# Gated cross-attention with a routed feed-forward: six expert tiles ahead of the last batch's routing

### What is the reference?

```python
# x (4, 256, 128), ctx (4, 256, 96), 8 heads of 64; 8 experts, 128 -> 512 -> 128
x = x + tanh(g_xattn) * (attention(layernorm(x), ctx, mask) @ W_o + b_o)
xn = layernorm(x)
e = argmax(softmax(xn @ Wr + br))               # one expert for each row
for i in range(8):
    xi = xn * (e == i)                          # other rows enter as zeros
    out += relu(xi @ W1[i] + b1[i]) @ W2[i] + b2[i]
x = x + tanh(g_ffn) * out
```

### Which lines change?

The first three batches' 768 rows are cut first: six full tiles are taken from the experts (each expert's full tiles, then the experts with the most rows over), and these six tiles run while the last batch is routed. The last batch's rows and what was left over form 11 more tiles, so 17 tiles in all. Batch 2 is projected, turned and routed in the two PSUM banks that hold the row maxima's scores, one to two pairs earlier, instead of in the shared bank. The buffer grows from 8 x 1024 + 128 to 8 x 1152 + 128 rows, so it takes 15 padding stores instead of 13. The last batch's bias is added on VectorE instead of by a product.

```diff
-    TILES = T // P + E - 1
-    ROWS = E * T + P
+    FULL = (B - 1) * S // P
+    LATE = max((T - full * P - (FULL - full) * -(-(((B - 1) * S) - full * P) // E) + E * (P - 1)) // P
+               for full in range(FULL + 1))
+    TILES = FULL + LATE
+    REGION = T + P
+    ROWS = E * REGION + P
...
         def h_bank(k, half):
-            return [bank_s2, bank_pv][half][k % 2]
+            return [bank_s2, bank_pv][half][k % 2] if k >= FULL else bank_s2[half]
+        def xs_bank(k):
+            return bank_s1[k % 2] if k >= FULL else bank_s1[0]
+        last_x1_banks = [bank_pv[0], bank_s1[1]]
+        last_logits_bank, last_rank_bank, left_bank = bank_s1[1], bank_pv[0], bank_pv[1]
...
# SyncE: the loads
             sp.wait_ge(s["tile_rows_ready"], 1)
+            start = tile_start(sp, 0)
+            sp.wait_ge(s["rows_sent"], 16 * last * IB)
+            load_tile(sp, 0, start)
+            for k in range(1, FULL):
+                load_tile(sp, k, tile_start(sp, k))
+            sp.wait_ge(s["tile_rows_ready"], 2)
+            start = tile_start(sp, FULL)
             sp.wait_ge(s["rows_sent"], 16 * NB)
...
# GpSimd
             for t in range(PAIRS):
+                if t == PAIRS - 2:
+                    norm(ahead)
                 add_key_blocks(t)
...
+                if t == PAIRS - 2:
+                    send(ahead - 1)
+            send(ahead)
...
-            send(last - 1)
+            for k in range(FULL):
+                pool.wait_ge(tile_loaded[k], 16)
...
# ScalarE
             def relu(k):
                 for half in range(2):
+                    if k == 0 and half == 1:
+                        keep_last_xnT()
...
# VectorE; cut_first_tiles is 8 small operations, place_first_tiles 8, cut 11, experts_of 3
+            place(ahead)
+            cut_first_tiles()
             normalise(PAIRS - 2)
-            place(last - 1)
+            place_first_tiles()
             normalise(PAIRS - 1)
+            experts_of(0, FULL)
... (last batch's residual, moments)
+            take_w1(0)
+            dve.wait_ge(s["c_ready"], 1)
+            dve.tensor_copy(c_x[:, :], bank_q[:, 0:D]).then_inc(s["c_kept"], 1)
... (last batch's normalised rows)
+            take_w1(1)
+            start_of_last()
+            take_w1(2)
... (last batch's logits to one-hot, both blocks in one)
+            finish(0)
... (last batch's slots)
             cut()
+            take_w1(3)
+            finish(1)
+            for a, z in ((2, FULL), (FULL, TILES)):
+                if a == FULL:
+                    dve.wait_ge(s["tile_sel_ready"], 2)
+                for k in range(a - 2 if a == FULL else a, z):
+                    if k + 2 < z:
+                        take_w1(k + 2)
+                    if k >= a:
+                        finish(k)
...
# TensorE
                 for part, do in parts.items():
                     do()
+                    if part == "scores" and t == PAIRS - 1:
+                        ahead_logits()
+                    if part == "attend" and t == PAIRS - 3:
+                        project_ahead()
+                    if part == "attend" and t == PAIRS - 2:
+                        turn_ahead_xn()
+                    if part == "attend" and t == PAIRS - 1:
+                        ahead_rank()
...
-            misc(TAIL[0])
+            others_sums()
... (last batch's projection)
-            others_sums()
-            for step in (turn_block, logits_block, rank_block):
-                for i in range(IB):
-                    step(i)
-            misc(TAIL[1])
-            for _ in range(KEEP_WARM // 2):
-                pe.matmul(bank_s2[1][:, P:2 * P], first_rows[:, :], first_rows[:, :], start=True, stop=True)
-            for _ in range(KEEP_WARM):
-                pe.matmul(bank_s2[1][:, P:2 * P], ident[:, :], ident[:, :], start=True, stop=True)
+            for k in range(2):
+                turn_xs(k)
+            up(0)
+            for i in range(IB):
+                turn_block(i)
+            up(1)
+            turn_xs(2)
+            last_logits()
             pe.wait_ge(s["tile_sel_ready"], 1)
+            down(0)
+            up(2)
+            turn_xs(3)
+            last_rank()
+            down(1)
+            for k in range(2, FULL):
+                if k + 1 < FULL:
+                    up(k + 1)
+                if k + 2 < FULL:
+                    turn_xs(k + 2)
+                down(k)
+            for _ in range(KEEP_WARM // 2):
+                pe.matmul(bank_s2[1][:, 3 * P:4 * P], first_rows[:, :], first_rows[:, :], start=True, stop=True)
+            pe.wait_ge(s["tile_sel_ready"], 2)
+            for k in range(FULL - 2, TILES):
... (the loop of before, for tiles 6 to 16)
```

More of the change, by code:

```diff
@@ L136, in gated_xattn_moe @@
         xn = rows[:, :, D:2 * D]
+        flat_qk_hi = qk_hi[:, :, :].rearrange("p q n -> p (q n)").bitcast(F32)
         flat_probs = probs[:, :, :, :].rearrange("p a b n -> p (a b n)")
-        tile_places = [flat_probs[:, k * ROW:(k + 1) * ROW] for k in range(TILES - NB)] + [rows[:, k, :] for k in range(NB)]
+        tile_places = [rows[:, k, :] for k in range(FULL)] + [flat_qk_hi[:, k * ROW:(k + 1) * ROW] for k in range(LATE)]
         pad = sb("pad", [P, ROW])
@@ L158, in gated_xattn_moe @@
         onehot = sb("onehot", [P, NB, E], BF16)
-        before = sb("before", [P, B + 1, E], BF16)
+        before = sb("before", [P, B, E], BF16)
         pos = sb("pos", [P, IB, E])
         slot = sb("slot", [P, NB], I32)
-        steps_n = sb("steps_n", [P, E, E])
+        PARTS = -(-(P - 1 + S) // P)
+        steps_first = sb("steps_first", [P, E, FULL])
+        steps_left = sb("steps_left", [P, E, PARTS])
         upto = sb("upto", [P, E, E])
-        tile_n = sb("tile_n", [P, TILES, E])
-        full = sb("full", [P, E, E])
+        tile_n = sb("tile_n", [P, LATE, E])
+        full = sb("full", [P, E, max(FULL, PARTS)])
+        share = sb("share", [1, E])
+        starts = sb("starts", [P, E])
+        fulls = sb("fulls", [P, E])
+        key = sb("key", [P, E])
+        longer = sb("longer", [P, E, E])
+        longer_n = sb("longer_n", [P, E, E])
+        place_n = sb("place_n", [P, E])
+        cut_n = sb("cut_n", [P, E])
+        delta = sb("delta", [P, E])
+        first_row = sb("first_row", [P, E + 1])
+        gap = sb("gap", [P, E])
+        base = sb("base", [P, E])
+        left = sb("left", [P, E])
         need = sb("need", [P, E])
@@ L216, in gated_xattn_moe @@
         last = B - 1
+        ahead = last - 1
         def misc_uses(t):
@@ L233, in misc_uses @@
                 uses += [("scores", ("rank", b - 2))] if rank_first else []
-                uses += [("attend" if rank_first else "scores", ("values", b + 1, 0))] if ahead else []
-                uses += [("scores", ("xnT", b - 1)), ("maxima", ("logits", b - 1))] if b == last else []
+                uses += [("attend" if rank_first else "scores", ("values", b + 1, 0))] if more else []
             return uses
@@ L240, in taken @@
             return [use for after, use in misc_uses(t) if after == part and use[0] in by]
-        TAIL = [("rank", last - 1), ("totals",)]
-        uses = [("mask",)] + [u for t in range(-LEAD, PAIRS) for _, u in misc_uses(t)] + TAIL
+        uses = [("mask",)] + [u for t in range(-LEAD, PAIRS) for _, u in misc_uses(t)]
         turn = {u: n for n, u in enumerate(uses)}
@@ L336, in _ @@
             sp.wait_ge(s["tile_rows_ready"], 1)
-            start = tile_start(sp, 1)
+            start = tile_start(sp, 0)
[5 more added lines that the diff above has]
+            start = tile_start(sp, FULL)
             sp.wait_ge(s["rows_sent"], 16 * NB)
-            load_tile(sp, 1, start)
-            for k in range(2, TILES):
+            load_tile(sp, FULL, start)
+            for k in range(FULL + 1, TILES):
                 load_tile(sp, k, tile_start(sp, k))
@@ L474, in _ @@
                     tile_constants()
-                if k == 2 and b >= 1:
+                if k == 2 and 1 <= b < last:
                     norm(b - 1)
-                if k == 3 and b >= 2:
+                if k == 3 and 2 <= b < last:
                     send(b - 2)
+                if t == PAIRS - 2:
+                    send(ahead - 1)
+            send(ahead)
             for i in range(IB):
@@ L585, in _ @@
                     guess(t - 2)
+                if t == PAIRS - 1:
+                    keep_ahead_xnT()
                 if t >= 0:
@@ L623, in relu @@
                     ins.then_inc(s["h_kept"], 1)
[L625 to L629, removed]
+            for a, z in ((0, FULL), (FULL, TILES)):
+                for k in range(a - 2, z):
+                    if k + 2 < z:
+                        keep_xs(k + 2)
+                    if a <= k + 1 < z:
+                        relu(k + 1)
         @block.vector
@@ L724, in residual @@
             def residual(b):
-                filled(dve, "project", b)
+                if b == ahead:
```

(108 more changed lines are left out.)

291 lines of the change are left out of this document (165 added, 126 removed).

### What did one profiled run look like?

The page is one execution under the profiler, slowest core; times in us unless marked ns, Lnnn a source line. Parts: engine busy times, 40 slices in busy tenths (PEclk is TensorE's granted clock), DMA queues, the critical chain, the costliest instruction groups (busy, mean ns, idle before and its releaser), DMA issues.

```text
span 151.9 us, 3521 instructions
## 1 busy us (share of the span) xinstructions
PE 136.2 (90%) x1203; PEld 112.5 (74%) x1203; DVE 89.9 (59%) x236; ACT 75.1 (49%) x185; POOL 65.4 (43%) x86
## 2 busy tenths in 40 slices
PE   5979868989999999999999899796959999999940
PEld 5958657758767877779666577485949999999940
DVE  0596985786658975789784675966711343433210
ACT  1545626667676466673647536201016555665700
POOL 7763003667863313333165333726400444554460
PEclk9999999999999999999999999999599999999995
DMA  4950000693945929669569450111143452000000
GB/s 125 234 151 0 5 1 0 221 289 120 325 103 195 306 74 310 165 165 286 144 195 289 99 184 0 37 39 69 69 121 115 136 137 85 9 25 29 19 0 0
DMA packets 20852, 18.52 MB, mean 122 GB/s; under 512 B 2915, under 2 KB 19088, under 8 KB 20836
## 3 DMA queue, kind: packets, MB, share of 16 engines
q1 hardware_dynamic: 18340, 15.94, 37.1%
q0 software_dynamic: 864, 1.58, 3.2%
q10 hardware_dynamic: 1632, 0.79, 2.1%
HBM read 8.10 MB, written 10.59 MB: 123 GB/s over the span
## 4 chain that ended last, share of the span: by engine, by line
PE 73%; DVE 9%; DMA 9%; issue 3%; ACT 2%; POOL 2%; SPq 0%; ACTq 0%; POOLq 0%
PE bank_pv L1080 9%; PE banks_s L1062 7%; PE banks_s L1232 5%; PE banks_s L1055 4%; PE bank_pv L1232 4%; PE bank_q L1248 4%; PE bank_misc L1248 4%; PE bank_misc L1093 4%; PE bank_pv L1084 4%; DMA wq_sb<-in_L_xattn_W_q_dram 3%; PE banks_s L1020 3%; PE banks_s L1024 3%; DVE maxima L708 2%; PE bank_misc L976 2%; PE bank_q L976 2%
## 5 line engine op out<-in xcount | busy, mean ns | idle before, releaser
L438 POOL TENSOR_TENSOR p_sum<-probs 128x512 f32<-128x512 f32 x16 | 20.7, 1291 | 41.8 <-ACT probs L563 35.9
L563 ACT ACTIVATE probs<-banks_s,mask_bias 128x512 f32<-128x512 f32 x32 | 21.3, 685 | 10.2 <-PE banks_s L1062 10.2
L708 DVE TENSOR_REDUCE maxima<-banks_s 128x4 f32<-128x1024 f32 x16 | 19.6, 1223 | 10.7 <-PE banks_s L1024 10.5
L1080 PE MATMUL bank_pv<-probs,v_sb 128*64 128x256 f32 x128 | 17.3, 392 | 0.0
L494 POOL DMA_INDIRECT out_dram<-a_place,probs x7 | 7.5, 1067 | 16.7 <-DVE a_place L936 16.7
L932 DVE COPY w_tile<-w_sb 128x516 f32 x15 | 6.4, 430 | 13.3 <-issue 7.9
L612 ACT ACTIVATE xsT<-banks_s 128x128 f32<-128x128 f32 x15 | 4.1, 277 | 20.0 <-PE banks_s L1222 20.0
L1080 PEld LDWEIGHTS bank_pv<-probs,v_sb 128*64 128x64 f32 x128 | 7.7, 136 | 4.5 <-ACT probs L563 0.4
L533 ACT ACTIVATE qk_hi<-bank_q 128x512 fp32r<-128x512 f32 x13 | 7.8, 598 | 5.3 <-PE bank_q L978 5.2
L702 DVE TENSOR_TENSOR qk_lo<-bank_q,qk_hi 128x512 fp32r<-128x512 f32 x13 | 8.9, 687 | 2.4 <-ACT qk_hi L533 2.1
L1055 PE MATMUL banks_s<-neg_rows,first_rows 64*128 64x512 f32 x32 | 8.0, 493 | 2.4 <-DVE maxima L708 1.4
(11 more groups left out here) (223 smaller groups left out, 339.4 us busy)
## 6 DMA issues: line engine op xcount, KB each, us to landing
routed<-pad SPq DMA_DIRECT2D x13, 642.5 KB, 6.8
w_sb<-in_L_ffn_W_dram SPq DMA_DIRECT2D x4, 768.0 KB, 6.9
rows<-routed SPq DMA_DIRECT2D x8, 128.5 KB, 2.1
w_sb<-in_L_ffn_W_dram SPq DMA_DIRECT2D x2, 512.0 KB, 5.5
probs<-routed SPq DMA_DIRECT2D x6, 128.5 KB, 2.2
x_sb<-in_x_dram SPq DMA_DIRECT2D x2, 256.0 KB, 4.7
ctx_sb<-in_ctx_dram ACTq DMA_DIRECT2D x2, 192.0 KB, 5.0
wq_sb<-in_L_xattn_W_q_dram ACTq DMA_DIRECT2D x1, 256.0 KB, 4.8
```

The source lines that it names most:

```text
L438: pool.tensor_tensor(p_sum[:, n % 2, :], probs[:, n % 2, 0, :], probs[:, n % 2, 1, :], ALU.add)\
L563: act.activation(probs[:, n % 2, jb, :].rearrange("p (k n) -> p k n", k=2), banks_s2[:, :, jb * S:(jb + 1) * S], ACT.Exp, bias=mask_bias[: ...
L708: dve.tensor_reduce(maxima[:, b, 2 * hp:2 * hp + 2, :].rearrange("p h n -> p (h n)"), banks_max(m)[:, :, :].rearrange("p k (n j) -> p (k n ...
L1080: pe.matmul(dst[DH * k:DH * (k + 1), 0:S], v_sb[:, b % 2, jb, h * DH:(h + 1) * DH], probs[:, n % 2, jb, k * S:(k + 1) * S], start=(jb == 0 ...
```

### How fast was the old version?

| what | value |
|---|---|
| median of 3 runs (lowest to highest) | 154.34 us (154.05 to 155.11) |
| the profiled execution's own time, its span | 153.7 us, 151.9 us |
| PE, DVE, ACT, POOL busy | 136.2, 89.9, 75.1, 65.4 us |
| granted TensorE clock, 100 to 108 us, 108 to 112 us | 0.94, 0.69 |
| PE, DVE busy within 112 to 118 us | 4.46, 0.78 us |
| PE, DVE busy within 121 to 126 us | 5.00, 1.58 us |

### Did it help?

New time over old: 1.104, so slower.

The kernel after the change takes 170.24 us (median, 169.76 to 171.4) against 154.19 us for the kernel before, run beside it: a ratio of 1.104, 95% interval 1.100 to 1.109. It is 16 us slower. Some executions of one and the same kernel are one to three per cent longer; all ratios here leave such slow runs out, so a ratio can differ from the quotient of two medians. The profiled execution's span is 169.7 us against 151.9 us.

A forecast was written before the change was run, and what follows sets the result against it. The path was taken to run through the last batch's routing, then a TensorE-bound tile loop. 3.1 us won, less 4.2 for two tiles, less 1.5 for draining and refilling, is 2.6 us slower: 157.0 us, range 153.2 to 160.0.

The forecast's parts named there:

- Batch 2 is routed about 1.5 us earlier, so the last batch's projection slips about 2 us, to 102.2 us: Ahead of the tiles: 3.4 us of new VectorE operations, batch 2 routed 1.5 us earlier, last projection from 100.2 to 102.2 us.
- The 16 VectorE operations: New small operations counted ahead of the last normalisation, at 0.21 us each, 3.4 us in all.
- Two more padding stores share a queue with the row maxima; not in the sum: On the queue of the row maxima: two added padding stores named as a possible cost, given no size.
- An idle wait may also cost clock; not in the sum: Ahead of the fourth tile: an idle wait of 3 us may also cost clock, given no size.
- The fourth tile's first layer 11.5 us behind the first one's, held by the cut in VectorE's order: First tile's products start near 105 us; the cut precedes the fourth tile's weight copy, so its first layer starts near 116.5.
- 1.5 us for draining and refilling between tile 5 and tile 6: In the tile loop: the weight copy waits for tile 5's output, costing 1.5 us.
- Two more tiles, 4.2 us: In the tile loop: 17 tiles instead of 15, at 2.12 us each, 4.2 us more work.
- The strongest way to the other side: batch 2's routing moves much further forward: Interleaved routing costs tiles nothing, fourth tile starts at 111 us, time about 151.5 us; faster by over 1% given 0.17.

### Why was the prediction wrong?

The prediction was 157.0 us with a range of 153.2 to 160.0; the time is 170.24 us.

**The main cause.** What the change does inside the attention stretch, so that batch 2 can be routed early, stalls the attention of the last batch, which TensorE had run nearly without a gap. The kernel before with only that part of the change (batch 2's projection, turn, logits and ranks moved forward, the new order of the shared bank, the two more padding stores) takes 164.54 us, 1.061 times the kernel before, of 1.104 for the whole change; its last projection ends at 110.36 instead of 100.16 us. A point is 1% of the kernel before's time: of these 6.1 points the two stores make 1.0 and the new order 1.9 when each is run alone. The other 3.2 belong to batch 2's early work or to the way in which the parts add up. Batch 2's rows go from the projection over VectorE, GpSimd's power and VectorE again back to TensorE, and in the kernel after TensorE stood from 96.0 to 98.8 us ahead of the last pair's scores, with 7.19 us busy in the window from 90 to 100 us. Moving that one turn behind the scores did not help (ratio 1.101): GpSimd's scatters and sums and batch 2's ranks then held the last projection, which ended only 1.2 us earlier, and that was lost again by the seventh tile. The remaining 4.3 points of the 10.4, by subtraction, come from what the change does behind the attention: the cuts, the six tiles among the last batch's routing and the two more tiles.

**"Batch 2 is routed about 1.5 us earlier, so the last batch's projection slips about 2 us, to 102.2 us": this is the step that failed.** The projection ended at 112.70 us, a slip of 12.5 us. Batch 2's ranks, at 96.49 us before, came at 105.19 us after, 8.7 us later and not earlier, and its first scatter at 106.97 instead of 102.85 us. The step took the new VectorE operations, took 1.5 us off, and left pairs 12 to 15 at their old pace. It did not ask which engine each new piece of work stands in front of. 10.2 us of the slip are there with the attention part of the change alone. The 16 VectorE operations that the step did count cost about what it said: 106.23 to 108.04 and 109.21 to 110.68 us, 3.3 us where 3.4 was the estimate. (The estimate took 0.21 us for one, from an old cut of 13 operations; the old cut has 14, so 0.195 us each and 3.1 us.)

**"Two more padding stores share a queue with the row maxima; not in the sum".** In the kernel before alone they cost 1.0 point (156.75 us, interval 0.4 to 1.6 points), and taken out of the kernel after they give 2 points back (169.62 us, ratio 1.084). A hint stood in the trace of the kernel before: there TensorE already waited for the maxima ahead of pair 14, which took 3.01 us to land.

**"An idle wait may also cost clock; not in the sum".** This is the largest of the terms that the prediction named and put at nothing. There were four stretches with waits of 1.4 to 2.8 us in the kernel after, and the granted clock was 0.50 from 82 to 88, 99 to 105, 116 to 118 and 126 to 132 us. With products whose output nothing reads put into these waits, a little shorter than each, the clock stayed at its upper level and the kernel took 164.66 us, a ratio of 1.062: 4.2 points, about 6 us. The part is shared: it lies partly in the attention stretch (the last projection 3.7 us earlier) and partly in the tiles, so it must not be added to the 6.1 points above. The Trainium skill, "TensorE: Matmul & The Clock Gate", part 1 on the HAM clock gate, says that the clock is not a boost but a throttle that activity releases, with two states; the traces agree (1.78 and 2.04 us against 0.89 us for a tile's first layer).

**"The fourth tile's first layer 11.5 us behind the first one's, held by the cut in VectorE's order": right.** The distance was 115.70 to 127.43, 11.73 us, with 2.49 us of waiting for the weight copy behind the cut. With that copy moved ahead of the cut the ratio fell to 1.077.

**"1.5 us for draining and refilling between tile 5 and tile 6": too small.** From the fourth to the seventh tile's first layer it took 11.94 us, where three tiles at 2.12 and 1.5 us would be 7.9. With the clock kept up it took 132.48 - 122.58 = 9.9 us; so 2.0 us of the excess of 4.1 is half clock and the rest is there at full clock.

**"Two more tiles, 4.2 us": right**, 23.20 against 18.98 us for the last stretch.

**"The strongest way to the other side: batch 2's routing moves much further forward".** It moved back.

What stays open: how the 3.2 points that neither the stores nor the order alone explain divide among batch 2's projection, turn, logits and ranks, and how much of them is only the parts adding up to more than their sum. Of batch 2's pieces only the turn was tried elsewhere, with its logits and ranks behind it.

### What carries over to other kernels?

Before work is moved forward into a stretch where the bound engine has no gaps, write down for each piece what it stands in front of on every engine, and follow the chain round: here two transposes, 0.7 us of TensorE's time, made it wait 2.81 us, as their input had to pass two other engines first. Price an idle wait of TensorE as the wait and the half clock behind it: here 4.2 points of 10.4 went away when the waits were filled. And where a small transfer gates the bound engine, count what is queued ahead of it, even if the added bytes are wanted only much later.

### What did the hardware show that was not expected?

VectorE's smallest operations took seven times as long when they met GpSimd's sum of two 128x512 arrays. GpSimd's and VectorE's timelines of the kernel after:

```profile
103.10 1.26 POOL L479 TENSOR_TENSOR p_sum<-probs 128x512 f32<-128x512 f32 x1 [1.84 <-ACT probs L611]
```

```profile
103.17 1.22 DVE L824 TENSOR_TENSOR ranked<-ties,rank_w 128x16 f32<-128x16 f32 x1
```

The second ends at 104.39 us, the first at 104.36. GpSimd's and VectorE's timelines of the kernel before:

```profile
94.41 1.28 POOL L438 TENSOR_TENSOR p_sum<-probs 128x512 f32<-128x512 f32 x1 [2.55 <-PE bank_pv L1084]
```

```profile
95.37 0.35 DVE L757 TENSOR_TENSOR ties<-biased,top 128x16 f32<-128x16 f32 x1
95.76 0.17 DVE L758 TENSOR_TENSOR ranked<-ties,rank_w 128x16 f32<-128x16 f32 x1
```

There `ranked` took 0.17 us. But `ties`, which started 0.32 us ahead of the end of GpSimd's sum at 95.69 us, took 0.35 us and ended at 95.72: the two engines met in the kernel before as well, and it cost little.

It happened in the kernel after at 90.58 us (1.21 us), at 97.37 and at 103.17 us. On its chain of waits lies one, the normalisation of batch 2's rows at 97.37 us: its first block took 1.39 us and both together 1.65, where both took 0.61 us before. That is a different operation, one array and two scalars for each row. In the run with the shorter idle products batch 2's one-hot was on the chain as well, with 1.24 us. The others were hidden behind TensorE. The Trainium skill, "SBUF — State Buffer", section "Who interferes with whom", says that a VectorE instruction with two SBUF inputs contends with a GpSimd instruction that reads SBUF, and calls the ports that the two engines share an exclusive lock; the trace agrees: the small operation ends 0.03 us behind the sum. When in the sum the operation starts decides what it pays, and the earlier routing of batch 2 moved the normalisation of its rows to a sum's start. What that costs was read from the traces and not tried by itself.

An identity product of 128x128 in float32 was recorded as two products and took 0.22 to 0.24 us at full clock, where 0.11 us had been reckoned from one record.
